# Graph attention over 200,000 edges: ScalarE fetches key and value rows for every eighth group, SyncE loads the edge attributes

**Profiler page.** How to read it: one execution, slowest core, us unless ns; L and a number is a source line. 1 busy time by engine, 2 the same in 40 slices (tenths; PEclk the granted TensorE clock), 3 DMA queues, 4 the chain that set the end, 5 groups by cost and what they waited for, 6 DMA issues and landing times.

```text
span 3966.8 us, 95692 instructions
## 1 busy us (share of the span) xinstructions
PE 3014.7 (76%) x21512; PEld 2860.7 (72%) x21512; DVE 2394.7 (60%) x7919; ACT 1044.3 (26%) x2426; POOL 2884.5 (73%) x3060
## 2 busy tenths in 40 slices
PE   6777787777887777777867778777777777787776
PEld 5776777777777767677757777777777777776775
DVE  5566666566656666666635565666666665656666
ACT  4222222222222222222212222222222222222222
POOL 2777777777777777777647777777777777777774
PEclk8777767777677777767656676666766766767666
DMA  7334333333333333333323333333333333333332
GB/s 220 94 91 128 93 92 93 94 91 93 93 91 96 91 93 92 96 91 94 86 59 88 89 88 90 92 89 90 88 90 91 90 88 90 88 90 91 90 89 61
DMA packets 341927, 371.54 MB, mean 94 GB/s; under 512 B 198274, under 2 KB 240388, under 8 KB 341348
## 3 DMA queue, kind: packets, MB, share of 16 engines
q0 software_dynamic: 97472, 199.82, 18.6%
q10 hardware_dynamic: 196544, 141.18, 13.5%
q1 hardware_dynamic: 47460, 26.67, 2.3%
HBM read 329.28 MB, written 38.07 MB: 93 GB/s over the span
## 4 chain that ended last, share of the span: by engine, by line
POOL 70%; issue 23%; PE 2%; DVE 2%; SPq 1%; DMA 1%; POOLq 1%; ACT 0%; ACTq 0%; DVEq 0%
POOL kv L539 70%; SPq L422 1%; POOLq L537 0%; DMA kv<-kv_table,src_slot 0%; SPq L412 0%; PE acc_bank L674 0%; POOLq L535 0%; PE e_bank L693 0%; PE hid_bank L615 0%; PE q_bank L663 0%; PE q_bank L693 0%; PE nt_bank L686 0%; PE e_bank L654 0%; DVE c_ssq L1157 0%; DMA nsum<-sums 0%
## 5 line engine op out<-in xcount | busy, mean ns | idle before, releaser
L539 POOL DMA_INDIRECT kv<-kv_table,src_slot x3046 | 2880.3, 946 | 1026.9 <-issue 1022.7
L654 PE MATMUL e_bank<-we_sb,attr 128*128 128x128 f32 x3132 | 712.7, 400 | 768.5 <-DVE prod L1357 645.2
L654 PEld LDWEIGHTS e_bank<-we_sb,attr 128*128 128x128 f32 x3132 | 622.3, 295 | 811.1 <-issue 810.3
L663 PE MATMUL q_bank<-q_win,onehot_t 80*128 80x64 f32 x6252 | 964.7, 320 | 15.8 <-issue 15.8
L663 PEld LDWEIGHTS q_bank<-q_win,onehot_t 80*128 80x128 f32 x6252 | 922.8, 234 | 72.2 <-issue 72.2
L1357 DVE TENSOR_TENSOR prod<-kv,e_bank 128x512 f32<-128x512 f32 (+1 forms) x392 | 263.2, 671 | 909.6 <-DMA kv<-kv_table,src_slot 865.5
L674 PE MATMUL acc_bank<-msg,onehot_f 128*80 128x68 f32 x6252 | 752.1, 298 | 0.0
L674 PEld LDWEIGHTS acc_bank<-msg,onehot_f 128*80 128x80 f32 x6252 | 725.3, 214 | 0.0
L872 ACT CAST onehot_t<-t_bank 80x1024 f32<-80x1024 bf16 x393 | 394.6, 1004 | 760.7 <-PE t_bank L647 570.6
L879 ACT ACTIVATE iota_bank<-clip 128x32 f32<-128x32 f32 x392 | 78.8, 201 | 1616.6 <-DVE clip L1379 1212.4
L1387 DVE TENSOR_TENSOR msg<-kv,iota_bank 128x512 f32<-128x512 f32 (+1 forms) x392 | 262.2, 669 | 226.8 <-ACT iota_bank L879 222.5
(11 more groups left out here) (137 smaller groups left out, 2277.8 us busy)
## 6 DMA issues: line engine op xcount, KB each, us to landing
sp_kv<-kv_table SPq DMA_DIRECT2D x8192, 0.5 KB
attr<-in_edge_attr_t ACTq DMA_DIRECT2D x396, 256.0 KB
kv<-kv_table,src_slot POOLq DMA_INDIRECT x3046
act_kv<-kv_table ACTq DMA_DIRECT2D x2048, 0.5 KB
sums<-carry ACTq DMA_DIRECT2D x392, 21.2 KB
q_win<-q_table ACTq DMA_DIRECT2D x392, 20.0 KB
sums<-zeros SPq DMA_DIRECT2D x8, 850.0 KB, 8.3
nsum<-sums ACTq DMA_DIRECT2D x94, 68.0 KB
```

The lines of the kernel that those rows point to most:

```text
L539: nc.gpsimd.indirect_dma_start(out=kv[:, s, t, :], out_offset=None, in_=kv_table[l][:, :], in_offset=bass.IndirectOffsetOnAxis(ap=src_slot ...
L654: last = pe.matmul(e_bank[:, t::TILES // 2, :], attr[:, s, t * P:(t + 1) * P], we_sb[:, l, :], start=True, stop=True)
L663: last = pe.matmul(q_bank[:, t, :], onehot_t[:, s % 2, t, :], q_win[:, s % 2, :], start=True, stop=True)
```

**Timings so far.**

| | us |
|---|---|
| median of 3 runs | 3974.54 (3965.46 to 3974.55) |
| the profiled execution | 3968.65 |
| its span in the profile | 3966.8 |
| PE busy | 3014.7 (76%) |
| VectorE (DVE) busy | 2394.7 (60%) |
| ScalarE (ACT) busy | 1044.3 (26%) |
| GpSimd (POOL) busy | 2884.5 (73%) |
| granted TensorE clock, mean | 0.704 |

**Reference program.**

```python
def exphormer_layer(h, edge_attr, src, dst, p):        # N=12500 nodes, E=200000 edges, D=64, H=4, L=2
    Qh = (h @ wq).reshape(n, H, DH)
    Kh = (h @ wk).reshape(n, H, DH)
    Vh = (h @ wv).reshape(n, H, DH)
    Eh = (edge_attr @ we).reshape(-1, H, DH)
    s = jnp.sum(Kh[src] * Qh[dst] * Eh, axis=-1, keepdims=True) / np.sqrt(DH)
    score = jnp.exp(jnp.clip(s, -5.0, 5.0))
    msg = Vh[src] * score
    wV = jax.ops.segment_sum(msg, dst, num_segments=n)
    Z = jax.ops.segment_sum(score, dst, num_segments=n)
    h_attn = (wV / (Z + 1e-06)).reshape(n, D)
    h1 = layer_norm(h + (h_attn @ wo + bo), g1, be1)
    ffn = jax.nn.relu(h1 @ w1 + b1) @ w2 + b2
    return layer_norm(h1 + ffn, g2, be2)

h = jnp.maximum(_layernorm(x, axis=-1), 0.0)
x = x + two_layers(h, edge_attr_64, src, dst)          # dst is sorted, src is random
```

**Modification.**

- ScalarE fetches a tile of every eighth group (three a round instead of one) into three buffers instead of one, 16 rows a group in every group: it reads 16 row addresses, issues 8 rows ahead of the exponentials and 8 after the one-hot copy. GpSimd gathers 185 tiles a round instead of 187.
- SyncE instead of ScalarE issues the loads of the edge attributes, each ahead of the rows that SyncE fetches in that group, after a wait for the attribute projection that frees the buffer.
- The sums of a layer are set to zero by one DMA that repeats a smaller tile of zeros ten times, instead of four DMAs. Some tiles of a second branch, which is not taken with these inputs, share memory with others, and the host lays out the list of sources to match.

```diff
-ACT_USED_AT = 20
-ACT_PART = [P * c // ACT_USED_AT for c in range(ACT_USED_AT + 1)]
-ACT_STRIDE = 8
+ACT_EVERY = 8
+ACT_ROUND = ROUND * RING // ACT_EVERY
+ACT_PART = [P * c // ACT_EVERY for c in range(ACT_EVERY + 1)]
+ACT_STRIDE = 16
+assert ACT_ROUND * ACT_EVERY == ROUND * RING and -(-P // ACT_EVERY) <= ACT_STRIDE and ACT_EVERY % RING == 0
...
-        act_all = sb("act_all", [1, ROUNDS * ACT_USED_AT * ACT_STRIDE], I32)
-        act_kv = sb("act_kv", [P, 2 * D])
+        act_all = sb("act_all", [1, ROUNDS * ACT_ROUND * ACT_EVERY * ACT_STRIDE], I32)
+        act_kv = sb("act_kv", [P, ACT_ROUND, 2 * D])
...
-                part = S_ROWS // ZERO_FILLS
-                for k in range(ZERO_FILLS):
-                    sp.dma_start(sums[l][k * part:(k + 1) * part, :].rearrange("(p r) c -> p (r c)", p=P),
-                                 zeros[:]).then_inc(sums_zeroed[l], 16)
+                rows = sums[l].rearrange("(p k r) c -> p k (r c)", p=P, k=ZERO_REPEATS)
+                sp.dma_start(rows, zeros[:].unsqueeze(1).to_broadcast([P, ZERO_REPEATS, S_ROWS // P * SW // ZERO_REPEATS]))\
+                    .then_inc(sums_zeroed[l], 16)
...
+            def load_attr(l, i, s):
+                sp.wait_ge(edge_projected, done(l * GROUPS + RING * i + s))
+                sp.sem_inc(sp_passed, 1)
+                sp.dma_start(attr[:, s, :], attr_group(RING * (i + 1) + s)).then_inc(attr_loaded[s], 16)
+
             def fetch_pass(l, t, j, first_round=False, last_round=False):
                 for s in range(RING):
+                    load_attr(l, ROUND * t + j, s)
                     fetch_rows(l, t, j, s, first_round, last_round)
...
                     for j in range(ROUND):
                         fetch_pass(l, ROUNDS - 1, j, last_round=True)
+                    for s in range(RING):
+                        load_attr(l, ITERS - 1, s)
...
+                    gather_group(l * GROUPS, 0)
                     with pool.Fori(0, (ITERS - 1) // GATHER_PASSES) as trip:
-                        for k in range(GATHER_PASSES * RING):
+                        for k in range(1, GATHER_PASSES * RING + 1):
                             gather_group(l * GROUPS + GATHER_PASSES * RING * trip + k, k % RING,
-                                         TILES - int(k % TILE_EVERY == TILE_EVERY - 1 or k == ACT_USED_AT))
-                    for s in range(RING - 1):
+                                         TILES - int(k % TILE_EVERY == TILE_EVERY - 1 or k % ACT_EVERY == 0))
+                    for s in range(1, RING - 1):
                         gather_group((l + 1) * GROUPS - RING + s, s)
...
-            def fetch_rows(l, t, p):
-
-                if p >= ACT_USED_AT:
-                    return
-                if p == 0:
-                    act.wait_ge(msg_ready, done(l * GROUPS + ROUND * RING * t + ACT_USED_AT - ROUND * RING))
+            def row_starts(l, t, p):
+
+                tile, part = divmod(p, ACT_EVERY)
+                k = ACT_ROUND * t + tile
+                if part == 0 and (l > 0 or tile == ACT_ROUND - 1 or not isinstance(t, int)):
+                    act.wait_ge(msg_ready, done(l * GROUPS + ACT_EVERY * (k + 1 - ACT_ROUND)))
                     act.sem_inc(act_passed, 1)
-                table = kv_table[l].rearrange("n c -> (n c)").bitcast(U8).unsqueeze(0)
                 _, starts = nc.values_load_multi_w_load_instructions(
-                    act_all[0:1, bass.ds((t * ACT_USED_AT + p) * ACT_STRIDE, ACT_PART[p + 1] - ACT_PART[p])],
+                    act_all[0:1, bass.ds((k * ACT_EVERY + part) * ACT_STRIDE, ACT_PART[part + 1] - ACT_PART[part])],
                     engines=[mybir.EngineType.Activation], min_val=0, max_val=(NP_ - 1) * ROW_BYTES,
                     skip_runtime_bounds_check_because="an edge's source is a node, so below N")
-                for r, start in zip(range(ACT_PART[p], ACT_PART[p + 1]), starts):
-                    act.dma_start(act_kv[r:r + 1, :].bitcast(U8), table[:, bass.ds(start, ROW_BYTES)])\
-                        .then_inc(act_kv_fetched, 16)
+                return list(zip(range(ACT_PART[part], ACT_PART[part + 1]), starts))
+
+            def fetch_rows(l, p, rows):
+
+                tile = p // ACT_EVERY
+                table = kv_table[l].rearrange("n c -> (n c)").bitcast(U8).unsqueeze(0)
+                for r, start in rows:
+                    act.dma_start(act_kv[r:r + 1, tile, :].bitcast(U8), table[:, bass.ds(start, ROW_BYTES)])\
+                        .then_inc(act_kv_fetched[tile], 16)
...
-            def load_attr(g, s, n):
-                act.wait_ge(edge_projected, done(n - RING))
-                act.dma_start(attr[:, s, :], attr_group(g)).then_inc(attr_loaded[s], 16)
...
                                 if not last:
-                                    fetch_rows(l, t, RING * j + s)
+                                    rows = row_starts(l, t, RING * j + s)
+                                    fetch_rows(l, RING * j + s, rows[:len(rows) // 2])
                                 if ending:
                                     if l + 1 < L:
                                         copy_h2_t(b, wb)
                                     write_sums(l, firsts[s], s - 1, n - 1, start and s == 1)
                                 if not ending:
                                     widen_onehot(s, n, here)
-                                load_attr(4 * i + s + RING, s, n + RING)
                             if second and s == 0:
                                 relu_hidden(l, b, wb)
+                            if edges and not last:
+                                fetch_rows(l, RING * j + s, rows[len(rows) // 2:])
                             if second and s == 3 and (edges or not first) and not ending:
...
+            def act_tile(t, j, s):
+
+                g = RING * j + s
+                if g % ACT_EVERY or (g == 0 and isinstance(t, int) and t == 0):
+                    return None
+                return (g // ACT_EVERY - 1) % ACT_ROUND
 
             def use_keys(l, t, j, s, n, last_pass):
 
-                by_sp, by_act = of_sp(j, s), of_act(j, s)
+                by_sp, a = of_sp(j, s), act_tile(t, j, s)
                 tile = (RING * j + s) // TILE_EVERY
-                a_round = sum(TILES - int(of_sp(k, s) or of_act(k, s)) for k in range(ROUND))
+                fetched = [int((RING * k + s) % ACT_EVERY == 0 or of_sp(k, s)) for k in range(ROUND)]
+                a_round = TILES * ROUND - sum(fetched)
                 short = (TILES - LAST_TILES) * int(s == RING - 1)
-                a_layer = ROUNDS * a_round + TILES - short
-                so_far = sum(TILES - int(of_sp(k, s) or of_act(k, s)) for k in range(j + 1)) - short * int(last_pass)
-                mine = LAST_TILES if last_pass and s == RING - 1 else TILES - int(by_sp or by_act)
+                whole_first = int(s == 0)
+                a_layer = ROUNDS * a_round + whole_first + TILES - fetched[0] - short
+                so_far = whole_first + TILES * (j + 1) - sum(fetched[:j + 1]) - short * int(last_pass)
+                mine = LAST_TILES if last_pass and s == RING - 1 else TILES - int(by_sp or a is not None)
                 dve.wait_ge(kv_gathered[s], 16 * (l * a_layer + so_far) + 16 * a_round * t)
                 dve.wait_ge(edge_projected, done(n))
                 last = v.tensor_tensor(prod[:, 0:mine], kv[:, s, 0:mine, 0:D], e_bank[:, 0:mine], ALU.mult)
                 if by_sp:
                     dve.wait_ge(sp_kv_fetched[l][tile % 2], 16 * P * (tile // 2 + 1) + 16 * P * (SP_ROUND // 2) * t)
                     last = v.tensor_tensor(prod[:, mine], sp_kv[:, tile % 2, 0:D], e_bank[:, mine], ALU.mult)
-                if by_act:
-                    dve.wait_ge(act_kv_fetched, 16 * P * (l * ROUNDS + t + 1))
-                    last = v.tensor_tensor(prod[:, mine], act_kv[:, 0:D], e_bank[:, mine], ALU.mult)
+                if a is not None:
+                    dve.wait_ge(act_kv_fetched[a], 16 * P * (l * ROUNDS + t + int(j + s > 0)))
+                    last = v.tensor_tensor(prod[:, mine], act_kv[:, a, 0:D], e_bank[:, mine], ALU.mult)
...
-                if by_sp or by_act:
-                    values = act_kv[:, D:2 * D] if by_act else sp_kv[:, (RING * j + s) // TILE_EVERY % 2, D:2 * D]
+                if by_sp or a is not None:
+                    values = act_kv[:, a, D:2 * D] if a is not None else sp_kv[:, (RING * j + s) // TILE_EVERY % 2, D:2 * D]
...
```

More of the change, by code:

```diff
@@ L75 @@
 NEWTON = 3
+ZERO_FILLS = 1
+ZERO_REPEATS = 10
 RSQRT_MAGIC = float(0x5F3759DF)
@@ L90 @@
 assert SP_PART[1] < SP_STRIDE and ITERS == ROUND * ROUNDS + 1 and SP_ROUND * TILE_EVERY == ROUND * RING
-ACT_USED_AT = 20
-ACT_PART = [P * c // ACT_USED_AT for c in range(ACT_USED_AT + 1)]
-ACT_STRIDE = 8
+ACT_EVERY = 8
[3 more added lines that the diff above has]
+assert ACT_ROUND * ACT_EVERY == ROUND * RING and -(-P // ACT_EVERY) <= ACT_STRIDE and ACT_EVERY % RING == 0
 assert GATHER_PASSES == ROUND
```

(64 more changed lines are left out.)

**Estimate beforehand.** The prediction took GpSimd's back-to-back gathers to bound the kernel: 3974.5 us less 40 us for 32 gathers gives 3934.5 us, plus 5 us for collisions, about 3940 us, range 3924 to 4060.

**Outcome.** Run time went up by 6.4%.

The changed kernel takes 4231.68 us (median of 4 runs, 4217.83 to 4233.72) against 3974.49 us: 257 us more, a ratio of 1.064, 95% interval 1.0628 to 1.0653. It is slower, and outside the range that was given.

What follows compares the result with a forecast made beforehand.

Steps and rivals of the forecast that it cites:

- GpSimd's chain of gathers: Edge loops: GpSimd issues indirect gathers without a pause, 1.25 us each, and with issue gaps fills 93% of the chain.
- 32 gathers of 1.25 us fewer: GpSimd in the edge loops: 2 tiles a round fewer, in 8 rounds and 2 layers, saving 40 us on the path.
- The attribute loads fit on SyncE: SyncE: 392 attribute loads of 0.46 us, 180 us, almost use up its 186 us of pauses for used tiles.
- ScalarE's iteration with 16 rows: ScalarE, per group: 5.56 us plus 10 rows of 0.36 and 0.6 for addresses, less 0.46, gives 9.3 us.
- The way to the slower side that was named: ScalarE at 0.19 us an address takes 10.6 us an iteration and sets the pace: about 4310 us; slower had chance 0.38.
- the forecast itself 0.6: ScalarE's address reading: 0.6 us more for 16 than for 6, an estimate assuming many are read more cheaply.
- 5 us in all for places where they collide: GpSimd, ScalarE and SyncE close to one pace: 5 us added to the forecast time for collisions.
- the 3934.5 us of GpSimd's pace: Whole kernel: 3974.5 us less the 40 us of gathers taken from GpSimd, before collisions are added.
- "some tenths" for node work: ScalarE: node work adds some tenths of a us on average to the 9.3 us iteration, nearly filling GpSimd's 9.64 us.

**Why the prediction was wrong.**

The main cause, stated outright: of the 16 rows that ScalarE issues in a group, the first 8 stand ahead of the exponentials and so also ahead of the node copies (node values turned for TensorE), for which TensorE waits. TensorE works in order and so holds back the spreading of the queries and the transposes behind them, whose result ScalarE needs for its next copy. Together they form one loop, and it turns more slowly than GpSimd: a group takes 10.4 to 10.7 us where GpSimd's gathers need 9.64. Moving just those 8 rows behind the exponentials and the node copies, with all work kept, took the time from 4232 to 4017 us; each against the kernel before in its own set of runs, the loss went from 257 to 50 us. Putting them behind the exponentials but directly ahead of the node copies took it to 4427 us. Between the kernels of 4017 and 4427 us only the place of the 8 rows against the node copies differs, and it is worth 410 us. The order with the rows ahead of the exponentials and behind the node copies was not run, so what the exponentials add to the 257 us by themselves is not shown.

**What was right.** The forecast took GpSimd's chain of gathers as what set the time before, and it did: 70% of the chain of waits. It put 32 gathers of 1.25 us fewer at 40 us; what was seen of this is 18 us. With half of ScalarE's rows left out, the 8 behind the exponentials kept, the kernel took 3949 us in one run, 18 us under the kernel before in the same set of runs; SyncE then made up 59% of the chain of waits. What is missing of the 40 us probably meets SyncE's own pace, which was not tested. The attribute loads fit on SyncE, as forecast: moved there alone, they gave 0.9998 of the time.

**What was right, but too dear.** ScalarE's iteration with 16 rows was put at 9.3 us; one that hardly waits takes 8.58 us in the trace of the changed kernel. The way to the slower side that was named, 0.19 us for each address and 10.6 us an iteration, reached 4310 us and so came near to the measured 4232 us, but by a cause that isn't there, which is luck: 16 addresses take 1.40 us in all, 0.25 us more than 6, where this way had 1.9 us more and the forecast itself 0.6.

**The step that failed.** The forecast summed each engine's own work in a group, found GpSimd, ScalarE and SyncE near 9.64 us a group, and added 5 us in all for places where they collide, without a reason for this size. In place of the 5 us the runs showed a loss of about 297 us against the 3934.5 us of GpSimd's pace. A sum for each engine leaves out what engines that wait for each other do to one another. ScalarE and TensorE hand work back and forth several times in a group, each in order. A timeline of one such turn in the changed kernel follows, first ScalarE, then TensorE (start us, us, instruction). The h_t copy is the node copy; hid_bank is the matmul of the node work that needs it, q_bank the spreading of the queries, t_bank the transposes, and onehot_t ScalarE's copy of their result:

```profile
3013.01 2.75 ACTq L940 DMA_DIRECT2D act_kv<-kv_table  x8
...
3016.19 0.35 ACT L844 COPY h_t<-nt_bank 64x256 f32<-64x256 f32 x1
...
3021.11 1.01 ACT L880 CAST onehot_t<-t_bank 80x1024 f32<-80x1024 bf16 x1 [2.69 <-PE t_bank L655]
```

```profile
3016.59 0.70 PE L623 MATMUL hid_bank<-h_t,w_sb 64*128 64x256 f32 x2 [1.31 <-ACT h_t L844]
3017.22 3.00 PE L671 MATMUL q_bank<-q_win,onehot_t 80*128 80x64 f32 x16
3020.01 1.06 PE L655 MATMUL t_bank<-ident_b,onehot 128*80 128x128 bf16 x8
```

TensorE waits for the copy, which waits for the rows; about 5 us later ScalarE waits for TensorE's transposes. ScalarE's second 8 rows were issued by 3019.93, so it stands for 1.2 us. Then the next 16 addresses and 8 rows follow ahead of the next node copy. In the pass from 3010.32 to 3050.40 two of four iterations are bound to TensorE in this way and last 10.8 and 9.8 us; one is ScalarE's own, 8.6 us; the last, 10.9 us, is ScalarE's own too and holds a store and the reading of the window starts. Their mean is 10.0 us, above 9.64. Without the two times that ScalarE stands for TensorE (1.2 us here, 0.8 us in the second iteration) it would be 9.5 us, my estimate, near the 9.3 us and "some tenths" for node work that were forecast. So ScalarE's own work was sized about rightly; that TensorE waits for ScalarE, and ScalarE for TensorE in turn, was not in the sum, and so little room was left under 9.64 us that short waits were enough. The Trainium skill, page "PSUM — Partial Sum Buffer", section "Engine vs sequencer instructions", states that ScalarE's queue is strictly first in, first out and that matmuls start and complete in program order; by that rule a late copy holds back every matmul behind it, and the trace agrees: q_bank starts only after hid_bank, 3017.22 behind 3016.59.

**The number of rows and their place.** With 8 rows ahead of the exponentials and none behind, the kernel took 4030 us; with 8 behind and none ahead, 3949 us. Equal work, 81 us apart (one run each; in these runs halves of ScalarE's tiles hold zeros). The number counts as well: from the first of these to the full 16 rows it is 202 us, and putting the attribute loads back on ScalarE in the changed kernel cost 124 us, about seven tenths of the time that the loads take there.

**Not the longest wait.** In the changed kernel VectorE's wait for the scores grew from 222 to 857 us, which looks like the cause. With the rows behind the exponentials, but ahead of the node copies, that wait fell to 327 us and the kernel got slower, 4427 us; VectorE now stood at the spread queries (q_bank) instead, 954 us. The kernel before, the changed kernel, and twice the one with the rows moved in this way (us in total, times, longest):

```profile
DVE msg L1387 <- ACT iota_bank L879: 222.5, 155, 4.8
```

```profile
DVE msg L1404 <- ACT iota_bank L887: 857.4, 371, 7.4
```

```profile
DVE msg L1405 <- ACT iota_bank L887: 327.5, 198, 5.6
DVE prod L1387 <- PE q_bank L671: 953.8, 216, 14.4
```

The long wait was where VectorE happened to stand, not what set the time. The waits of TensorE for node copies rank the kernels that fetch all rows rightly: 99 us in the kernel before, 284 at 4017, 440 at 4232, 505 at 4356 (the attribute loads back on ScalarE), 833 at 4427. They rank them without giving the size of the loss.

**What stays open.** The mean granted TensorE clock is 0.676 in the profile of the changed kernel against 0.704 before, and 0.699 with the rows moved. In the trace of the changed kernel a q_bank took 3.61 us (from 3044.16) at a granted clock of 0.50, the lower of the two levels (1.2 GHz), and 2.04 us (from 3034.88) at 0.96, nearly all at the higher (2.4 GHz), so the loop is longer when the clock is low. All q_bank and transposes to t_bank together took 1265 us before, 1423 us in the changed kernel and 1357 us with the rows moved; even if every one lay on the path, 66 us of the 215 us between the last two would be theirs. And in layer 1 the moved rows ran at the full gather pace at 0.69, the same clock as before. How much of the 257 us the clock carries was not separated from what the loop does to it. What keeps layer 0 of the kernel with moved rows at 1252 instead of 1296 gathers in 1620 us was not tested either; 44 gathers of 1.25 us are 55 us, about the 50 us by which it is still slower than the kernel before.

**What to carry to other kernels.**

When work is added to an engine that isn't the bottleneck, don't compare its sum with the period of the slowest engine only: find the instructions that another in-order engine waits for, and follow the loop back to the first engine. Issue work that is not urgent behind such instructions rather than just ahead of them; here the order alone moved the time between 4017 and 4427 us. And the longest wait in a list isn't the cause until a change that removes it also removes the time.

**What was unexpected of the hardware.**

Reading addresses into ScalarE's registers is cheap in bulk: 6 took 1.15 us (3026.40 to 3027.55 in the kernel before), 7 took 1.37 us (3054.66 to 3056.03 there), 16 took 1.40 us (3031.40 to 3032.80 in the changed kernel). Each is the time from the end of the load of a query window to the first row:

```profile
3054.34 0.32 ACTq L907 DMA_DIRECT2D q_win<-q_table  x1
3056.03 2.45 ACTq L927 DMA_DIRECT2D act_kv<-kv_table  x7
```

The time isn't proportional to the count, so a cost per address from a small count misleads: 0.19 us each, from the 6, would be 3.1 us for 16.
